# Norm scales folded into the next layer's weights, bank-by-bank hand-over of Q and K, and another order of the sort's row loads

### Which function is being tuned?

```python
h = _ln(h + agg / tot[:, None], gn, bn)          # after the first messages
for i in range(4):
    Q = _ln(h @ Wq[i], gq[i], bq[i])
    K = _ln(h @ Wk[i], gk[i], bk[i])
    score = (Q[src] * K[dst]).sum(-1) + 0.1 * (edge_attr * Q[src][:, :40]).sum(-1) + logm[dst]
    es = jnp.exp(jnp.minimum(score - segment_max(score, src)[src], 20.0))
    alpha = es / (segment_sum(es, src)[src] + 1e-10)
    aggi = segment_sum(alpha[:, None] * (h[dst] @ Wm[i]), src)
    z = jnp.concatenate([h, aggi], -1) @ Wu[i]
    z = jnp.where(z > 0, z, 0.01 * z)
    h = _ln(h + z, go[i], bo[i])
```

### Which lines change?

The scale and bias of the norms gn/bn and go/bo (layers 0 to 2) are no longer applied to the rows: the node stages store the bare normalised rows, and the scale is multiplied into Wq, Wk, Wu and the product of Wm and Wu of the next layer, the bias becoming a row of the weights met by a column of ones. The weights of all layers are made once, within the first messages, and stored to DRAM; the four weight stages and one load stage are gone. z is now two products side by side, 0.99z and 0.01z plus the residual, so that leaky ReLU and residual are one Relu and one addition; the product is twice as wide and fills all four banks of psm. Q and K are handed over per bank. In the sort the key rows are loaded one chunk ahead and the payload load follows the other loads. The scatters of the pair sort are divided among the stages in another way.

```diff
-        wqk = sb("wqk", [2 * H, 2, 2 * H])
-        wz = sb("wz", [2 * H, H])
-        wtmp = sb("wtmp", [2 * H, 4, H])
+        wqk = sb("wqk", [2 * H + 1, 2, 2 * H])
+        wz = sb("wz", [2 * H + 2, 2 * H])
...
@@ -700,16 +701,17 @@
                     load_lo(0)
                     load_keys(0)
                     load_lo(1)
-                    load_keys(1)
                     tables_out(sp, s)
                     for n in range(NCH):
                         if n + 2 < NCH:
                             sp.wait_ge(s["r_square"], n + 1)
                             load_lo(n + 2)
-                            sp.wait_ge(s["r_equal"], (n + 1) * CH)
-                            load_keys(n + 2)
-                            sp.wait_ge(sc[n % 2], (n // 2 + 1) * 16 * CH)
-                            load_pay(n + 2)
+                        if n + 1 < NCH:
+                            sp.wait_ge(s["r_equal"], n * CH)
+                            load_keys(n + 1)
+                        if n >= 2:
+                            sp.wait_ge(sc[n % 2], n // 2 * 16 * CH)
+                            load_pay(n)
                     sp.wait_ge(s["h_st"], 96)
...
+            def each(name):
+                return a[name].rearrange("l k n -> k l n")
+            for dst, src in ((w_qk[:, :, 0], each("Wq")), (w_qk[:, :, 1], each("Wk")), (w_m, each("Wm")),
+                             (w_u1, each("Wu")[0:H]), (w_u2, each("Wu")[H:2 * H]),
...
+                               for of, name in ((gain_of, "go"), (bias_of, "bo")) for l in range(LAYERS - 1)],
+                             (bias_row[:, 0], a["bn"].rearrange("(l n) -> l n", l=1)),
+                             (bias_row[:, 1:LAYERS], a["bo"][0:LAYERS - 1].rearrange("(x l) n -> x l n", x=1))):
...
+            v.wait_ge(s["w_ld"], 15 * 16)
+            link(v.memset(w_none, 0.0))
+            link(v.tensor_reduce(w_mean, w_qk, AX.X, ALU.add))
+            link(v.tensor_scalar(w_mean, w_mean, -1.0 / H, None, ALU.mult))
+            link(v.tensor_tensor(w_qk, w_qk, bc(w_mean, H), ALU.add))
...
+            v.sem_inc(s["w_dve"], 1)
+            flat_qk = w_qk.rearrange("k l a n -> k l (a n)")
+            link(v.tensor_tensor(w_in, flat_qk, bc(gain_of, 2 * H), ALU.mult))
+            link(v.tensor_tensor(w_own[:, :, 0], w_u1, bc(gain_of, H), ALU.mult))
+            link(v.tensor_scalar(w_own[:, :, 1], w_own[:, :, 0], 0.01, None, ALU.mult))
+            link(v.tensor_scalar(w_own[:, :, 0], w_own[:, :, 0], 0.99, None, ALU.mult))
+            for n in range(LAYERS):
+                link(v.scalar_tensor_tensor(w_own[:, n, 1], ident[0:H, 0:H], gain_of[:, n:n + 1], w_own[:, n, 1], ALU.mult, ALU.add))
+            v.wait_ge(s["w_pe"], 2)
+            link(v.tensor_copy(w_m2, ps[1][0:H, 0:LAYERS * H].rearrange("k (l n) -> k l n", n=H)))
+            v.sem_inc(s["w_dve"], 1)
+            link(v.tensor_tensor(w_agg[:, :, 0], w_m2, bc(gain_of, H), ALU.mult))
+            link(v.tensor_scalar(w_agg[:, :, 1], w_agg[:, :, 0], 0.01, None, ALU.mult))
...
+
+            pe.wait_ge(s["w_ld"], 15 * 16)
+            for n in range(LAYERS):
+                last = pe.transpose(ps[0][0:H, n * H:(n + 1) * H], w_m[:, n], ident[0:H, 0:H])
+            last.then_inc(s["w_pe"], 1)
+            pe.wait_ge(s["w_dve"], 1)
+            for n in range(LAYERS):
...
                     with sp.Fori(0, IT) as it:
                         for b in range(2):
                             wait_apart(sp, s["f_tr"], it * 2 + b - 1 + START)
                             sp.dma_start(bufB[:, b, :, 0:RBF], tiles(d_edges)[:, bass.ds((it * 2 + b) * CH, CH), 3:W1]).then_inc(ld[b], 16)
+                    weights_stores(sp, s)
...
                     link(v.tensor_copy(node_i[:].unsqueeze(2), G[:, :, GE:GE + 1]))
                     link(v.tensor_tensor(G[:, :, 0:GE], G[:, :, 0:GE], bc(is_end[:], GE), ALU.mult))
+                    weights_vector(v, s)
                     scan_columns(v, s, GE, True)
...
@@ -1442,8 +1574,8 @@
                         row = [hz[:, b, r, 0:H] for r in rows]
                         if leaky:
                             v.wait_ge(s["u_leak"], n + 1)
-                            both(lambda q: v.tensor_tensor(tmp2[:, rows[q], 0:H], z_part(b, q, size[q]), tmp2[:, rows[q], 0:H], ALU.max))
-                            both(lambda q: v.tensor_tensor(y[q], tmp2[:, rows[q], 0:H], row[q], ALU.add))
+                            both(lambda q: v.tensor_tensor(by_pair(y[q]), z_pair(q, 1), by_pair(tmp2[:, rows[q], 0:H]), ALU.add))
+                            both.join()
                             v.sem_inc(s["u_zread"], 1)
                         elif product:
                             v.wait_ge(s["u_z"], n + 1)
...
+                            if ahead:
+                                finish(it, b)
                             if norm:
                                 later(variance, it, b + 1, last)
                             if final and n:
                                 finish2(n - 1)
-                            finish(it, b)
+                            if not ahead:
+                                finish(it, b)
                             if final:
                                 begin2(n)
...
-                    def leak(n, b):
+                            act.copy(xT[0:KZ, q * 512:q * 512 + k * P], psw[0:KZ, q, 0:k * P]).then_inc(s["u_cp"], 1)
+
+                    def leak(n):
                         act.wait_ge(s["u_z"], n + 1)
-                        for q, k in HALVES:
-                            link(act.mul(tmp2[:, 8 * q:8 * q + k, 0:H], z_part(b, q, k), 0.01))
+                        for q in range(2):
+                            link(act.activation(by_pair(tmp2[:, 8 * q:8 + 6 * q, 0:H]), z_pair(q, 0), ACT.Relu))
                         act.sem_inc(s["u_leak"], 1)
+
+                    def square(n, b):
+                        act.wait_ge(s["u_centred"], n + 1)
+                        link(act.activation(tmp2[:, :, H:2 * H], tmps[:, b % 2, :, 0:H], ACT.Square))
+                        act.sem_inc(s["u_sq"], 1)
...
-                                leak(n + 1, b + 1)
+                            if leaky and not ahead and not (last and b + 1 == RING):
+                                leak(n + 1)
                             if product and not (last and b + 2 >= RING):
                                 copy(n + 2)
+                            if ahead and not (last and b + 1 == RING):
+                                square(n + 1, b + 1)
+                            if ahead and not (last and b + 2 >= RING):
+                                leak(n + 2)
...
                             for t in range(4 * q, 4 * q + k):
-                                last = pe.transpose(psw[0:2 * H, q, (t % 4) * P:(t % 4 + 1) * P], hz[:, b, t, :], ident[:])
+                                last = pe.transpose(psw[0:KZ, q, (t % 4) * P:(t % 4 + 1) * P], hz[:, b, t, 0:KZ], ident[:])
                             last.then_inc(s["u_tr"], 1)
 
                         with pe.Fori(0, ST) as it:
@@ -1636,20 +1782,25 @@
                                 wait_apart(pe, s["u_hz"], n + 1 + START)
                                 for q, k in PARTS:
                                     turn(b, q, k)
-                                wait_apart(pe, s["u_zread"], n - 1 + START)
+                                wait_apart(pe, s["u_zread"], n - (0 if leaky else 1) + START)
                                 for q, k in PARTS:
                                     wait_apart(pe, s["u_cp"], n * 4 + q + 1 + START)
                                     for t in range(4 * q, 4 * q + k):
+                                        if leaky:
+                                            bank, at = (t // 4, t % 4) if t < 8 else (2 + (t - 8) // 3, (t - 8) % 3)
+                                            done = pe.matmul(psm[:, bank, at * 2 * H:(at + 1) * 2 * H],
+                                                             xT[0:KZ, t * P:(t + 1) * P], wz[0:KZ, :], start=True, stop=True)
+                                            continue
                                         done = pe.matmul(psm[:, 2 * (b % 2) + t // 8, (t % 8) * 64:(t % 8) * 64 + H],
-                                                         xT[:, t * P:(t + 1) * P], wz[:], start=True, stop=True)
+                                                         xT[0:2 * H, t * P:(t + 1) * P], wz[0:2 * H, 0:H], start=True, stop=True)
...
 
             def rows_T(b):
 
-                return xT[:, b % 2 * (CH // 2 * P):(b % 2 + 1) * (CH // 2 * P)]
+                return xT[0:2 * H + 1, b % 2 * (CH // 2 * P):(b % 2 + 1) * (CH // 2 * P)]
...
@@ -1715,13 +1871,17 @@
                             wait_apart(pe, s["q_cp"], n + 1 + START)
                             if not last or b < RING - 1:
                                 turn((b + 1) % RING, (it + (b + 1) // RING) * 16 + 16)
-                            wait_apart(pe, s["q_read"], n - 1 + START)
```

(124 more changed lines are left out.)

142 lines of the change are left out of this document (71 added, 71 removed).

### What did one profiled run look like?

One profiled execution on the slowest core, in us unless ns is written; L12 is line 12 of the kernel. 1 busy time (PEld: TensorE's weight loads), 2 busy tenths in 40 slices (PEclk: granted clock), 3 DMA queues, 4 the chain that ended last, 5 costly groups with the idle time before them and its releaser, 6 DMA issues. The chain is left out here.

```text
span 9821.4 us, 81829 instructions
## 1 busy us (share of the span) xinstructions
PE 3690.1 (38%) x19005; PEld 2913.1 (30%) x19005; DVE 5231.7 (53%) x14540; ACT 1628.2 (17%) x2943; POOL 5834.0 (59%) x5515
## 2 busy tenths in 40 slices
PE   7662673940544185441850027500241002420043
PEld 3651452520511175111850026400231002420043
DVE  8665555357597685976754377733864111111133
ACT  1441010311300033000330013300121000100011
POOL 1562677750077675776757710277276776777676
PEclk9876775555666566665565555655555555555555
DMA  1342224213422034220442213422121112221233
GB/s 43 110 111 60 71 80 76 52 28 69 94 49 52 14 70 90 49 52 14 68 90 48 52 25 68 87 52 46 35 52 33 29 39 45 58 43 35 44 74 70
DMA packets 1643399, 558.98 MB, mean 57 GB/s; under 512 B 1534230, under 2 KB 1574758, under 8 KB 1641382
## 3 DMA queue, kind: packets, MB, share of 16 engines
q1 hardware_dynamic: 1467174, 388.22, 18.2%
q0 software_dynamic: 176000, 168.44, 9.1%
HBM read 386.89 MB, written 169.32 MB: 57 GB/s over the span
## 5 line engine op out<-in xcount | busy, mean ns | idle before, releaser
L1812 POOL DMA_INDIRECT hz<-k_h_rows,far_idx x1008 | 1069.1, 1061 | 307.1 <-issue 307.1
L1630 PE MATMUL psw<-ident,hz 128*96 128x128 f32 x2352 | 529.7, 417 | 1271.0 <-DVEq L1427 1270.9
L1384 POOL DMA_INDIRECT bufA<-scanned_rows,end_idx x784 | 754.1, 962 | 275.3 <-issue 248.8
L1643 PEld LDWEIGHTS psm<-wz,xT 96*128 96x128 f32 x4704 | 823.1, 275 | 46.4 <-issue 45.3
L1630 PEld LDWEIGHTS psw<-ident,hz 128*96 128x96 f32 x2352 | 446.4, 198 | 1308.8 <-issue 1287.5
L1643 PE MATMUL psm<-wz,xT 96*128 96x48 f32 x4704 | 827.3, 354 | 16.5 <-ACT xT L1573 16.1
L1802 POOL DMA_INDIRECT bufC<-k_h_rows,first_end x4 | 3.8, 958 | 1253.5 <-POOLq L104 1253.5
L1812 POOL DMA_INDIRECT bufA<-k_h_rows,far_idx x560 | 622.0, 1111 | 170.6 <-issue 170.6
L1930 DVE TENSOR_TENSOR_SCAN G<-same_prev,G 128x56 f32<-128x56 f32 x672 | 149.7, 304 | 960.0 <-ACT G L1909 960.0
L859 POOL DMA_INDIRECT edges_by_src<-G,slot_i x392 | 382.9, 977 | 440.9 <-DVE slot_i L810 322.9
L1573 ACT COPY xT<-psw 96x512 f32<-96x512 f32 (+1 forms) x672 | 323.8, 533 | 1750.4 <-PE psw L1630 1736.1
(11 more groups left out here) (433 smaller groups left out, 12766.3 us busy)
## 6 DMA issues: line engine op xcount, KB each, us to landing
k_h_rows<-bufC SPq DMA_DIRECT2D x224, 336.0 KB
hz<-k_h_rows SPq DMA_DIRECT2D x224, 336.0 KB
bufD<-edges_by_src SPq DMA_DIRECT2D x140, 280.0 KB
hz<-keys_by_tile SPq DMA_DIRECT2D x28, 896.0 KB
scanned_rows<-G SPq DMA_DIRECT2D x14, 1372.0 KB
hz<-k_h_rows,far_idx POOLq DMA_INDIRECT x1008
node_rows<-G SPq DMA_DIRECT2D x28, 574.0 KB
hz<-low_digits_by_tile SPq DMA_DIRECT2D x14, 896.0 KB
```

Source lines behind the costliest of these rows:

```text
L1384: pool.indirect_dma_start(bufA[:, b, t, 0:HC], None, d_seg[:, :], bass.IndirectOffsetOnAxis(ap=end_idx[:, at:at + 1], axis=0)).then_inc(g[ ...
L1630: last = pe.transpose(psw[0:2 * H, q, (t % 4) * P:(t % 4 + 1) * P], hz[:, b, t, :], ident[:])
L1643: done = pe.matmul(psm[:, 2 * (b % 2) + t // 8, (t % 8) * 64:(t % 8) * 64 + H], xT[:, t * P:(t + 1) * P], wz[:], start=True, stop=True)
L1812: pool.indirect_dma_start(landing[b][:, t, :], None, d_kh[:, :], far).then_inc(g[b], 16)
```

### How fast was the old version?

| what | value |
|---|---|
| median of 3 runs | 9808.82 us |
| profiled execution | 9823.1 us, span 9821.4 us, mean granted clock 0.597 |
| busy: VectorE, GpSimd, TensorE, ScalarE | 5231.7, 5834.0, 3690.1, 1628.2 us |
| sort: rank loop | about 200 to 825 us |
| first messages, scan, first node stage | about 1550 to 2110, 2110 to 2210, 2210 to 2495 us |
| layer 0: Q/K; node stage | 2505 to 2685; 3409 to 3706 us |
| layer 1: Q/K; node stage | 3733 to 3918; 4635 to 4938 us |
| layer 2: Q/K; node stage | 4965 to 5150; 5820 to 6105 us |
| layer 3: Q/K; final node stage | 6125 to 6305; 6985 to 7578 us |

### What was predicted before the run?

The prediction took the kernel as a row of stages with barriers, each with its own bound; its terms summed to -362 us, giving 9450 us, 8 in 10 between 9340 and 9580 us.

### Faster or slower?

Change in run time: -3.1%.

The kernel after takes 9504.37 us (median of 4 runs, 9500.38 to 9507.73) against 9808.62 us before: ratio 0.9691, 95% interval [0.9675, 0.9708], 304 us faster. 9450 us had been forecast, with 9340 to 9580 as the range.

A forecast was written before the change was run, and what follows sets the result against it.

The forecast's parts named there:

- The sort: Rank loop: digit-row load queued behind a payload load that waits for a scatter; removed, 19.4 us per chunk, -80 us.
- The scans: Two segment scans outlasted by their 60 scatters, VectorE idle; with 40 and none, about -27 and -42 us.
- The weight stages: Stage before each layer leaves all engines nearly idle; about 18 us each, four times, -72 us.
- the load stage: The gn/bn load stage: removing it gives -8 us.
- making the weights in the first messages: First messages: making the weights there hides behind their gathers but for +6 us.
- The node stages: Scale and bias leave: first stage -50 us; fewer scatters, stages 0 and 1 -7, -20; TensorE limits stage 2 to -45.
- Q/K stages: Bank hand-over gives -12 us each in layers 0 and 3; layer 1 +12 us with 142 scatters, layer 2 -5 us.
- The strongest other side: Late key rows slow the sort (+170 us), z's single banks serialise node stages (+134 us): 9903 us; slower given 0.02.

### Why was the prediction right in its outcome, and which steps were wrong?

**The outcome.** The kernel got 304 us faster (9808.6 to 9504.4 us), against 362 us forecast. No single part does it. In the two profiled executions, which lie 319.6 us apart, the three layer node stages with the weight stages behind them gave 152.7 us, the sort 105.3 us, the softmax and scan stages 70.9 us, the first node stage with its weight stage 61.6 us, the final node stage 16.2 us, small changes elsewhere 10.3 us; the four Q/K stages took 97.4 us back. The main causes are less work for VectorE in the node stages, weight stages that are gone, and a load order in the sort that no longer holds up GpSimd; the Q/K stages came out 114 us worse than forecast and the other parts together 72 us better. That these misses cancel in part is luck.

**The sort (forecast -80 us).** The reason was right, the size too small. SyncE's queue held the load of the digit rows behind a payload load that waited for a scatter. With only the order of those loads changed in the old kernel it took 9700.7 instead of 9807.0 us. The prediction left 19.4 us per chunk; in truth GpSimd waited once, for the first chunk, where it had waited 24 times, and its scatters alone set the pace: 990 ns each and 123.4 us of issue in all, about 18.3 us per chunk.

**The scans (forecast -69 us, measured -70.9 us).** Two scan stages had outlasted their scans, because VectorE was done while GpSimd still scattered. With 40 scatters instead of 60 in layer 0 and none in layer 1 the stretch from softmax to node stage went from 166.5 to 139.6 and from 166.5 to 122.0 us, the latter as long as in the layers that never had scatters (121.5 us). The new division of the scatters wasn't run alone, so this term rests on the two traces.

**The weight stages (forecast -72 us), the load stage (-8 us) and making the weights in the first messages (+6 us).** The four weight stages took 17.8, 17.5, 17.7 and 17.1 us in the old trace, 70 us in all. The load stage took 4.6 us and not 8 us; first messages, scan and load stage together became 4.2 us shorter (forecast: 2 us), so making the weights there costs less than 1 us.

**The node stages (forecast -50 us for the first, -7, -20 and -45 us for layers 0 to 2, without weight stages).** With the weight stages taken off they measured -43.8, -14.2, -26.2 and -60.0 us. The first one was held by VectorE, as forecast: its busy time there fell by 46.8 us. That scatters bound those of layers 0 and 1 was right: two further VectorE operations per chunk left them at 289.2 and 277.8 us (289.7 and 279.5 us without). Each scatter was also shorter, 1.01 and 1.02 us on average instead of 1.04 and 1.05 us, which the forecast left out and which makes up the rest (some 6 us over 210 and 200 scatters). (The two stages had lasted 303.9 and 305.7 us; the 294 to 296 us of the prediction are the time of their scatters.) For layer 2 the prediction took TensorE to hold the stage back at its granted clock of 0.50, that is 1.2 GHz, and therefore gave only 45 us. That step was wrong: the time went with VectorE's. Its busy time in that stage fell by 67.1 us (231.3 to 164.2 us) and the stage by 60.0 us (284.5 to 224.5 us), a chunk from 9.4 us to 7.4 us. The same two added operations made VectorE's busy time 31.8 us longer and the stage 28.4 us longer, so VectorE's chain sets the pace there in the new kernel; for the old one this rests on the trace. The clock did not stay at 0.50 either: over most of the stage it went from 0.59 to 0.82. Whether the higher clock gave a part of the 60 us was not tried alone.

**The final node stage (left out of the forecast, measured -16.2 us).** Its scatters are issued as before, at 1024 ns of mean busy time instead of 1066 ns, and 392 x 42 ns = 16.5 us is as much as the whole difference. They run beside a VectorE that does one operation per chunk less; that this is why was not tried.

**The step that failed most: Q/K stages (forecast -12 us each in layers 0 and 3, +12 us and -5 us in layers 1 and 2; measured +23.8, +23.0, +24.6 and +26.0 us).** The prediction said that handing over bank by bank shortens the wait between the engines. It shortened no wait that bound the stage and made two things longer. With the whole-chunk hand-over put back (and the products in their old order with it), and the folded weights left as they are, the kernel took 9430.0 us instead of 9504.4 us and the four stages 747.9 us instead of 834.2 us: this is the cause of 86 of the 97 us, and the remaining 11 us are less than the 16 us by which the same code differed between two kernels. The two parts:

- *The rows come late.* The third bank is finished only behind the sums of the next chunk, and the signal that lets SyncE store the chunk and load rows four chunks on waits for it. With the rows loaded one chunk earlier the stages took 786.6 us: 48 us back. With the third bank finished right behind the first two they took 813.6 us, 21 us back, as VectorE then needs 6.5 us per chunk.
- *VectorE's chain got longer.* With the rows loaded early each chunk takes 6.37 us where three chunks of the old kernel took 5.7 us each; in these 6.37 us VectorE waits almost only for its own last step. There are three reductions of 2.10 us together instead of one of 1.55 us, and a wait of about 0.3 us behind each part. Its busy time per stage rose from 110 to 126 us. The prediction had looked at TensorE's 39 of 50 us, and counted neither the added steps nor the ring of four loads.

What was ruled out: the bias row (without it 207.6 to 215.6 us per stage), and the 142 and 130 scatters beside layers 1 and 2 (the stages without scatters grew as much).

The Trainium skill, Perfetto Trace Analysis, Optimizing Scalar/DVE Operations, says that breaking up instructions may let work finish sooner where VectorE is not saturated but makes other engines wait, and that each operation carries a fixed access overhead. This case agrees with the second half (2.10 us for the three reductions against 1.55 us for one), and the first half's gain did not appear. VectorE waited for ScalarE's squares 46.9 us in the first old Q/K stage, 17.3 us of that at its start:

```profile
DVE col L1764 <- ACTq L1746: 46.9, 28, 17.3
```

That leaves (46.9 - 17.3) / 28 = 1.1 us of waiting per chunk, which is the most that an earlier start of the sums could have saved.

**The strongest other side** was a sort slowed by late key rows and node stages serialised by z's single banks (one set of four instead of two pairs in turn), 9903 us. VectorE did wait for key rows, 70.6 us in all, but the scatters outlast it in the rank loop, since GpSimd waited for no place after the first chunk; and TensorE did wait for z's banks, 15.3 us in node stage 2, inside a stage that became shorter all the same.

### What carries over to other kernels?

Before a hand-over is cut into pieces, count the steps of the engine that closes the loop, each with its own wait, and follow each signal to what it releases: here a count that came 4.4 us behind the second bank held back a load four chunks on. A load queue that is served in order passes on every wait in front of it; putting the one load that waits for a scatter behind the others was worth 105 us for a few lines. Before an engine is called the limit of a stage, compare what its busy time and the stage do together: in the node stage of layer 2 VectorE's busy time fell by 67 us and the stage by 60 us. And a stage that ends at a barrier should carry only as much side work as its own engines cover.

### What did the runs show of the hardware that was not expected?

One scatter beside a segment scan took 39 us. GpSimd's timeline in the scan stage of layer 0, before:

```profile
3320.65 1.42 POOL L995 DMA_INDIRECT half_sorted<-pair,pos_i  x1 [0.30 <-issue]
3322.37 0.96 POOL L995 DMA_INDIRECT half_sorted<-pair,pos_i  x1 [0.30 <-issue]
...
3327.83 39.03 POOL L995 DMA_INDIRECT half_sorted<-pair,pos_i  x1 [0.30 <-issue]
3367.17 0.96 POOL L995 DMA_INDIRECT half_sorted<-pair,pos_i  x1 [0.30 <-issue]
```

VectorE's row of operations beside it:

```profile
3324.92 41.10 DVE L1039 SCALAR_TENSOR_TENSOR G<-lead,col,G 128x392 f32 x49 [0.37 <-DVE col L1034]
```

While VectorE ran its scans each scatter took 1.42 us; in the pause between, 0.96 us; and beside the row of 49 scalar_tensor_tensor operations that add the carries, one scatter lasted 39.03 us, until the last of them was done. Two scatters of 0.96 and 1.32 us had still been placed in the row's first 3 us. The kernel after shows the same, with 39.02 us. So for 39 of the 88 us that a scan takes, one scatter is placed, however few or many there are. The Trainium skill, SBUF — State Buffer, Who interferes with whom, says that a VectorE instruction with two SBUF inputs contends with a GpSimd instruction that reads SBUF; by that rule, the trace agrees on the contention (these operations read `lead` and G, both in SBUF, and the scatter reads its rows from there). The wait lasts over nearly the whole row of instructions and not over one. The scans read two SBUF inputs too, and beside them a scatter took 1.42 us and not 39 us; why is not settled by these runs.

TensorE's granted clock was lower in the stage in which TensorE was the busier. In the old node stage of layer 2 it was busy 36.3 of 40 us at 0.50 to 0.66 (5950 to 5990 us), in the new one 42.7 of 50 us at 0.66 to 0.96 (5660 to 5710 us), with waits of up to 2.8 us between products and transposes. What makes the difference is not settled by these runs.
